# Routing steps of four batches re-timed around the last scores of an attention core

## What was changed

The routing steps had one table of offsets, started anew per batch at slot 0, 22, 44 and 84 after the last row score. They now have a table for each batch, in which batches 0 and 1 and the end of batch 1 and the start of batch 2 interleave; batch 3 starts at 82. The stores of batch 0 begin at fill 2 of round 15 instead of fill 4 and end in fill 8 instead of round 16; batch 1's all stand at fill 0 of round 16. The variances and scales get a slot per batch.

```diff
-        var, rstd, msq = sb("var", [P, TB]), sb("rstd", [P, TB]), sb("msq", [P, TB])
+        var, rstd, msq = sb("var", [P, NB, TB]), sb("rstd", [P, NB, TB]), sb("msq", [P, TB])
...
-        AT = {("A", 0): 0, ("A", 1): 1, ("H", 0): 4, ("H", 1): 5, ("power",): 8, ("normed", 0): 10, ("normed", 1): 11,
-              ("Y", 0): 13, ("Y", 1): 14, ("L",): 17, ("ranks",): 18, ("picks",): 19, ("exp",): 19, ("R",): 21}
-        SINCE = (0, 22, 44, 84)
+        CHAIN = (("A", 0), ("A", 1), ("H", 0), ("H", 1), ("power",), ("normed", 0), ("normed", 1), ("Y", 0), ("Y", 1),
+                 ("L",), ("ranks",), ("picks",), ("exp",), ("R",))
+        AT = ((0, 1, 3, 4, 6, 10, 11, 13, 14, 16, 17, 19, 19, 21), (5, 6, 8, 9, 12, 14, 15, 18, 20, 23, 24, 25, 25, 27),
+              (22, 23, 26, 27, 28, 31, 32, 34, 35, 37, 38, 39, 39, 41), (82, 83, 85, 86, 88, 90, 91, 93, 94, 96, 97, 98, 98, 100))
...
-                d = SLOTS * u + q - (NFILL - LEAD) - SINCE[b]
-                out += [(b,) + step for step, at in AT.items() if at == d]
+                d = SLOTS * u + q - (NFILL - LEAD)
+                out += [(b,) + step for step, at in zip(CHAIN, AT[b]) if at == d]
...
         def sends(u, f):
 
-            if u == NUNIT - 1 and f >= 4:
-                return [(0, f - 4)]
-            late = {(NUNIT, 0): [(0, i) for i in range(NF - 4, TB)], (NUNIT, 1): [(1, i) for i in range(TB)],
-                    (NUNIT + 1, NF - 1): [(2, i) for i in range(TB)]}
+            late = {(NUNIT - 1, f): [(0, f - 1)] for f in range(3, NF)}
+            late[NUNIT - 1, 2] = [(0, 0), (0, 1)]
+            late[NUNIT, 0] = [(1, i) for i in range(TB)]
+            late[NUNIT + 1, NF - 1] = [(2, i) for i in range(TB)]
             return late.get((u, f), [])
...
             def power(b):
                 pool.wait_ge(s_hv, b + 1)
-                pool.tensor_tensor(rstd[:, :], var[:, :], net.mhalf[:, 0:TB], ALU.pow).then_inc(s_pow, 1)
+                pool.tensor_tensor(rstd[:, b, :], var[:, b, :], net.mhalf[:, 0:TB], ALU.pow).then_inc(s_pow, 1)
...
-                dve.scalar_tensor_tensor(var[:, :], msq[:, :], RMS_EPS, mv[:, :, 1], ALU.add, ALU.add).then_inc(s_hv, 1)
+                dve.scalar_tensor_tensor(var[:, b, :], msq[:, :], RMS_EPS, mv[:, :, 1], ALU.add, ALU.add).then_inc(s_hv, 1)
...
-                    ins = dve.scalar_tensor_tensor(y[:, b, i, 0:D], net.U[:, b * TB + i, :], rstd[:, i:i + 1],
+                    ins = dve.scalar_tensor_tensor(y[:, b, i, 0:D], net.U[:, b * TB + i, :], rstd[:, b, i:i + 1],
```

## What the kernel has to compute

```python
def ffn(x, ...):                       # x: 4 x 1024 x 128, called twice in the network
    h = x + attention(rms_norm(x, norm1_w), Wq, Wk, Wv, Wo)     # causal, 16 heads of 8, 4 groups
    return h + moe(rms_norm(h, norm2_w), router_w, router_b, W1, b1, W2, b2, W3, b3)

def moe(x, ...):
    logits = x @ router_w + router_b   # 8 experts
    topv, topi = top_k(logits, 2)
    topw = softmax(topv)
    ...                                # each expert's up, gate and down products
    return sum over the 2 experts of topw * expert(x)

x = x + 0.5 * ffn(layernorm(x))
x = x + mamba_block(layernorm(x))
x = x + 0.5 * ffn(layernorm(x))
```

## Where the time went without the edit

| what | value |
|---|---|
| median of 3 runs | 2832.31 us (2832.25 to 2833.94) |
| profiled execution, its time / its span | 2831.7 us / 2829.9 us |
| busy: TensorE, VectorE, ScalarE, GpSimd | 2290.9, 2258.8, 1579.3, 1439.4 us |
| indirect stores of the core phase on GpSimd | 0.96 us each, most begin 1.26 us after the one before |
| one steady round of scores (maxima of two units split, layer 2) | 2375.48 to 2400.91 us: 25.43 us |
| 513.5 to 579.4 us: TensorE, VectorE, ScalarE, GpSimd busy | 54.68, 34.81, 33.39, 23.26 of 65.9 us |
| 579.4 to 602.0 us | 8.82, 8.13, 2.48, 17.83 of 22.6 us |
| 602.0 to 640.0 us | 11.81, 15.37, 2.65, 24.13 of 38.0 us |
| first tokens' turn in the expert phase, layer 1 | 667.00 us |

### Profiler output for the unedited kernel

One profiled execution on the slowest core, in us unless ns is written; L12 is line 12 of the kernel. 1 busy time (PEld: TensorE's weight loads), 2 busy tenths in 40 slices (PEclk: granted clock), 3 DMA queues, 4 the chain that ended last, 5 costly groups with the idle time before them and its releaser, 6 DMA issues. The chain is left out here.

```text
span 2829.9 us, 37845 instructions
## 1 busy us (share of the span) xinstructions
PE 2290.9 (81%) x12282; PEld 1078.3 (38%) x12282; DVE 2258.8 (80%) x4784; ACT 1579.3 (56%) x2424; POOL 1439.4 (51%) x1148
## 2 busy tenths in 40 slices
PE   4699999845995598888888988776599999844995
PEld 2133333334883233333333333233133333433884
DVE  5698999644876399999999999956599999644875
ACT  4177777513663655647556656424277777612663
POOL 4133432263443189888998998863112222273443
PEclk9599999857997699999999999998599999857998
DMA  2454221015774055545555555520200000014774
GB/s 72 141 191 152 92 81 43 7 42 184 225 230 148 32 183 171 184 172 179 178 182 173 186 172 181 182 100 19 79 20 25 25 28 20 6 42 164 234 232 169
DMA packets 126644, 349.91 MB, mean 124 GB/s; under 512 B 33072, under 2 KB 42480, under 8 KB 119536
## 3 DMA queue, kind: packets, MB, share of 16 engines
q1 hardware_dynamic: 115216, 324.14, 34.2%
q0 software_dynamic: 9984, 20.99, 2.0%
q10 hardware_dynamic: 1248, 2.36, 0.3%
HBM read 284.24 MB, written 63.18 MB: 123 GB/s over the span
## 5 line engine op out<-in xcount | busy, mean ns | idle before, releaser
L1875 POOL TENSOR_TENSOR ms_hc<-ms_hs,ms_Cs 128x1024 f32<-128x1024 f32 x256 | 620.3, 2443 | 62.5 <-DVE ms_hs L1841 32.9
L1593 PE MATMUL ms_psY<-ms_hc,identf 128*128 128x512 f32 x1024 | 511.4, 623 | 39.4 <-POOL ms_hc L1875 38.5
L1841 DVE TENSOR_TENSOR_SCAN ms_hs<-ms_dA,ms_psB 128x1024 f32<-128x1024 f32 x208 | 475.5, 2286 | 8.2 <-ACT ms_dA L1757 1.0
L835 ACT ACTIVATE f0c_probs<-f0c_ps 128x512 f32<-128x512 f32 x576 | 311.1, 599 | 171.3 <-PE f0c_ps L688 168.7
L835 ACT ACTIVATE f1c_probs<-f1c_ps 128x512 f32<-128x512 f32 x576 | 311.2, 599 | 142.0 <-PE f1c_ps L688 139.4
L1757 ACT ACTIVATE ms_dA<-ms_delta,ms_negA 128x1024 f32<-128x1024 f32 x208 | 235.1, 1142 | 133.2 <-DVE ms_hs L1841 133.1
L1593 PEld LDWEIGHTS ms_psY<-ms_hc,identf 128*128 128x128 f32 x1024 | 194.3, 196 | 251.5 <-issue 147.8
L1835 DVE TENSOR_TENSOR ms_psB<-ms_psB,ms_du 128x1024 f32<-128x1024 f32 x208 | 252.1, 1212 | 4.3 <-PE ms_psB L1583 3.2
L671 PE MATMUL f0c_ps<-f_KS,f_QS 48*128 48x512 bf16 (+3 forms) x768 | 217.7, 351 | 28.3 <-PEq L2013 22.6
L671 PE MATMUL f1c_ps<-f_KS,f_QS 48*128 48x512 bf16 (+3 forms) x768 | 216.5, 348 | 27.7 <-PEq L2013 22.3
L858 DVE CUSTOM_DVE_ANT_0 f0c_masked<-f0c_ps,f0c_cmask 128x384 f32<-128x384 f32 (+3 forms) x512 | 215.6, 487 | 6.2 <-PE f0c_ps L671 4.7
(11 more groups left out here) (423 smaller groups left out, 4479.2 us busy)
## 6 DMA issues: line engine op xcount, KB each, us to landing
ms_Cs<-c_rows SPq DMA_DIRECT2D x256, 512.0 KB, 4.4
f_experts<-expert_parts SPq DMA_DIRECT2D x46, 1536.0 KB, 7.5
ms_Bs<-c_rows SPq DMA_DIRECT2D x48, 512.0 KB, 3.8
token_rows<-f0c_zero SPq DMA_DIRECT2D x64, 272.0 KB, 3.5
f_tokens<-token_rows SPq DMA_DIRECT2D x46, 272.0 KB, 2.9
expert_parts<-f0c_parts SPq DMA_DIRECT2D x8, 1536.0 KB, 6.2
f_QS<-q_parts SPq DMA_DIRECT2D x128, 48.0 KB
f_QS<-q_parts SPq DMA_DIRECT2D x192, 32.0 KB
```

The lines of the kernel that those rows point to most:

```text
L835: act.activation(probs[:, hu, f % 3, 0:w], ps2[n % 3][:, 0:w], ACT.Exp, scale=DK ** -0.5).then_inc(s_ex, 1)
L1593: ins = pe.matmul(psY[:, hf], net.identf[:, :], hc[k % HCR][:, hf], start=(n == 0), stop=(n == NS - 1), skip_group_check=True)
L1841: dve.tensor_tensor_scan(hs[k % HSR][:, way], decay[:, way], fed[:, way], 0.0, ALU.mult, ALU.add).then_inc(s_sc, 1)
L1875: pool.tensor_tensor(hc[k % HCR][:, :], hs[k % HSR][:, :], Cs[k % CR][:, :], ALU.mult).then_inc(s_hc, 1)
```

## Timing with the edit

The edit hardly moved the run time (-0.35%).

The changed kernel takes 2821.53 us (median of 6 runs, 2816.19 to 2827.84) against 2832.1 us before (6 runs, 2827.73 to 2833.94): ratio 0.9965, 95% interval 0.9948 to 0.9982. It is faster by about a third of one per cent, some 10 us, where 30 us had been forecast.

What follows compares the result with a forecast made beforehand. Routing, not score work, was taken to bound the kernel where the change acts. Gains of 11 us behind the last select and 5 us before it, 16 per layer, 32 in all less a few, gave 2802 us, 8 in 10 between 2789 and 2815.

Steps and rivals of the forecast that it cites:

- what bounds the stage: Last 48 score slots: routing bounds, not score work; 62.8 us taken, 33.9 needed, some 29 us engines standing in routing chains.
- the term behind the last score: GpSimd behind the last mask select: 16 stores, one power, 16 stores, 43.6 us against 54.7, a gain of 11 us.
- the last score comes 5 us earlier: Last mask select: 5 us earlier per layer, as batches 0 and 1 overlap, though batch 2's whole chain must fit in.
- steps that collide: In-order steps of both layers colliding: a few us taken off the 32 us gain, leaving 2802 us.
- The other side: Three interleaved chains block VectorE, TensorE and GpSimd; scores end 14 us later per layer, 2838 us; chance of slower 0.04.
- the likeliest case: Whole kernel: 16 us won per layer, 32 us in all less a few for collisions, 2802 us.
- the power of batch 2 behind seven stores: On GpSimd, part of the slower outcome: batch 2's power is held behind seven stores; no size of its own given.

## Looking back

### Why the prediction was wrong

The forecast was 2802 us, 16 us won per layer: 11 us behind the last score and 5 us because the last score would come earlier. Measured were 2821.53 us against 2832.1 us, ratio 0.9965.

**Half right: what bounds the stage.** It was said that the last 48 score slots take 62.8 us where about 34 would do, because the engines, each in its program's order, stand in the routing chains for the other 29. With all routing taken out of those slots they took 29.6 us, at a granted TensorE clock of 1.00, so it is the routing that makes the stage long. But TensorE did not stand for most of it: of those 62.8 us in the kernel before it was busy in 53.0 and idle in 9.8, and without the routing busy in 26.9 and idle in 2.8. Most of the extra time is TensorE at work: on the routing's own matmuls, and on all of them at a mean granted clock of 0.78. There were less than 10 us of idle TensorE to hide another chain in, not 29.

**Right: the term behind the last score.** Six stores at 1.3 us and one power (1.7 us, batch 2's scales 1/rms on GpSimd) leave GpSimd's queue there, and batch 3's scales no longer wait for batch 2's chain: 54.7 us to the end of batch 2's stores were to become 43.6. From the last select to batch 3's last store the trace has 80.3 us before and 68.4 after in layer 1, 80.3 and 68.3 in layer 2: 12 us won in each.

**Wrong: the last score comes 5 us earlier.** The last mask select of the scores came 9.8 us later in layer 1 and 6.9 us later in layer 2, measured from the split of the last unit's maxima. That is the failed step, and the main cause of the measured outcome: batch 2's whole routing chain, moved in among the last scores, costs 12.8 and 15.6 us there, more than the 12 us that the change wins behind them, and only the gain from interleaving batches 0 and 1 keeps the change ahead. With batches 0 and 1 interleaved and batch 2 left late, both with the old order of stores, the scores took 59.6 and 59.3 us; with batch 2's table moved in as well, 72.4 and 74.9. The interleaving of batches 0 and 1 did give what was hoped, 6.0 and 7.3 us against 65.6 and 66.6 before, and the six stores moved forward cost 3.0 us in one layer and gained 1.4 in the other. The sum is -6.0 + 12.8 + 3.0 = +9.8 us in layer 1 and -7.3 + 15.6 - 1.4 = +6.9 us in layer 2. It takes the parts in one order, from one trace each; the same program took 2 us more in one trace than in another, so batch 2's share is clear and that of the stores is not. With the old tables the moved stores came with scores that were 4.4 and 3.6 us shorter.

**Why batch 2 costs so much there.** The forecast laid a chain of about 26 us beside the slots and took the overlap as nearly free, with under 2 us of the 32 set aside for steps that collide. In the changed kernel that chain took 37.5 us in layer 1, from batch 2's first turn (541.34) to its row places (578.82). Its steps stand at fixed places in the order of every engine, and the slots between them were far fewer than its latency: from batch 2's second projection (H) to the first turn of its normalized rows (Y) the table leaves seven slots, some 4.3 us at the 0.62 us per slot of the stage without routing, while statistics, power and normalized rows kept that turn until 8.8 us after the projection (554.16 to 562.95). VectorE had batch 2's variance ready only at 559.7 us, 18.4 us after that batch's first turn, with batch 1's ranks, picks and places in between; in the kernel before, batch 3, alone, took 9.2 us for the same steps (601.89 to 611.06). TensorE stood 3.33 us, and from 560 to 585 us its granted clock was 0.52, nearly its lower level of 1.2 GHz, at which a 64x512 score matmul takes 0.60 us instead of 0.39.

More than half of the cost goes with where the steps stand, and it is paid in clock more than in standing. With batch 2's steps behind its power moved apart, and nothing else changed, the scores were 8.7 and 8.9 us shorter (2807.2 us beside 2826.46 us of before), 6.7 and 9.0 of them behind the point where the two programs part, out of the 12.8 and 15.6 that batch 2 costs. TensorE's idle time in the scores hardly changed (8.9 to 7.3 us, 8.2 to 8.6); the same matmuls took 7.1 and 9.3 us less, at a granted clock of 0.80 and 0.86 instead of 0.71 and 0.72. With 16 extra transposes in front of each of the three waits the scores were 5.4 and 3.3 us shorter although work was added, at a clock of 0.84 where the changed kernel had 0.69 and 0.71 (from the select of fill 5 on); the times of these runs alone don't separate the two kernels. What is left of batch 2's cost, about 6 us per layer, was not taken apart. What sets the clock in this stage stays open: in the changed kernel it fell during the stand of 3.33 us, but also between 543 and 544 us, where TensorE had stood no longer than 0.68 us since 528.

The Trainium skill, in "TensorE: Matmul & The Clock Gate", section "HAM oscillation — how this bites in real kernels", describes a kernel in which waits between bursts of matmuls drop the clock, so that each burst starts cold. At the stand of 3.33 us this trace agrees: the four transposes behind it took 1.09 us. At the stand of 2.51 us (until 527.88) it agrees only in part: the first transposes behind it still took 0.63 us, and the clock fell 2 us later.

**The other side was named but priced at 4%.** The strongest way to a slower kernel was three chains blocking the engines, with scores that end 14 us later per layer. That happened to two thirds and a half of that size (9.8 us in layer 1, 6.9 in layer 2), and the likeliest case had almost none of it. Its other half, the power of batch 2 behind seven stores, did not happen: GpSimd was idle for 9.07 us ahead of that power in layer 1.

**What is left.** Per layer 2.2 and 5.1 us were won from the maxima's split to batch 3's last store, 7.3 together. The medians differ by 10.6 us, the profiled spans by 3.8. The untouched part between the layers varied from 1763.6 to 1771.8 us over eight traces and was 3.8 us longer in the changed kernel's trace than in that of before, which accounts for the small difference of the spans; the 3.3 us between 7.3 and the medians' 10.6 lie within the same variation. What makes that part vary was not looked into.

### What to carry to other kernels

When a dependent chain is placed into the fixed order of in-order engines, compare the slots between two of its steps with the latency between them: here seven slots, some 4.3 us, stood against 8.8 us, and the work queued behind that step waited. Count the idle time of the engine that the chain shall hide on before counting on it: TensorE had 9.8 us in a stage of 62.8. And look at the granted clock, as moving seven slots between two steps changed TensorE's idle time by less than 2 us and its busy time by 7 to 9. Before moving a chain out of a tail into a full stage, take both stages from the trace and price the move as saved behind minus lost inside; here it was 12 won against 7 to 10 lost, and seven slots more between batch 2's power and its next step, with the steps behind it moved along, gave back 7 to 9 us per layer of that. Undo the parts one at a time: here the interleaving of two batches alone was worth about as much as the whole change, and the moved stores alone made the kernel 0.9% slower.

### What the runs showed of the hardware

TensorE's granted clock fell during or within some 2 us after stands of 2.4 to 3.3 us. In order: the kernel before; the kernel with extra transposes (two lines); the changed kernel; the one with batch 2's steps apart (two lines).

```profile
524.29 1.09 PE L764 MATMUL f0c_ps<-identf,f_rows 128*128 128x128 f32 x4 [2.40 <-DVE f_rows L918]
```

```profile
557.94 0.66 PE L768 MATMUL f0c_ps<-identf,f_rows 128*128 128x128 f32 x4 [2.35 <-DVE f_rows L922]
...
559.96 1.08 PE L714 MATMUL f0c_psO<-f0c_probs,f_VA 128*32 128x256 f32 x8
```

```profile
543.00 3.08 PE L770 MATMUL f0c_ps<-w_router_w,yT 128*128 128x8 f32 x16 [0.68 <-ACT yT L825]
```

```profile
563.80 0.64 PE L714 MATMUL f0c_psO<-f0c_probs,f_VA 128*32 128x256 f32 x8 [1.68 <-POOL f0c_probs L594]
564.37 3.39 PE L770 MATMUL f0c_ps<-w_router_w,yT 128*128 128x8 f32 x16
```

In the kernel before it had fallen by the end of a stand of 2.40 us: the next four transposes took 1.09 us, where 0.65 us was usual. With the extra transposes it fell 2 us after a stand of 2.35 us: the transposes at 557.94 still took 0.66 us, and from 559.96 us on matmuls were slow. But a long stand was not needed ahead of a fall. In the changed kernel the clock fell between 543 and 544 us (0.76 in that microsecond, 0.50 in the next), while TensorE was doing 16 router products and had stood no longer than 0.68 us since 528; with batch 2's steps apart it fell between 564 and 565 us, again in the router products, behind stands of 1.12 and 1.68 us. And it need not rise again soon in a stage that keeps TensorE busy: in the changed kernel it was at its lower level from 565 to 580 us (granted clock 0.50) while TensorE was busy in 14.1 of those 15 us.
